# Recurrence and shared MLP: bias of the residual rows added in pairs through the steps, second input product placed ahead of the second step

### What does this kernel compute?

```python
x = x + _L0_ffn_ref(_L0_cond_ref(x, cond_1024, ...), ...)
# layer 1
xW = jnp.einsum('ntd,dh->nth', x, Wx) + b
def step(prev_h, xw):
    next_h = jnp.tanh(prev_h @ Wh + xw)
    return (next_h, next_h)                       # 64 steps, h0 = cond_1024
...
yov = jax.nn.relu(xf @ ow1 + ob1) @ ow2 + ob2     # xf: all rows of h
out = y_tok + yov * (1.0 - vmask)                 # y_tok: the expert's row
...
x = x + out
```

### What was edited?

GpSimd's 32 additions are no longer one loop per quarter of the rows. For each quad it waits for the tanh of the quad's second step (`h_done` at `n * 8 + 4`) and then adds the bias to the two rows with the quad's number; every fourth quad it also waits for its quarter of the load. On TensorE `inputs(1, 1)`, the input product of the second quad, is issued between the first and the second step of quad 0, and no longer at the start of quad 1. Everything else stays.

```diff
@@ gpsimd
         pool.wait_ge(S["rest_loaded"], 64)
-        for n in range(4):
-            pool.wait_ge(x1_loaded[n], 32)
-            with pool.Fori(n * CHUNK, (n + 1) * CHUNK) as j:
-                row = x1_rows[:, bass.ds(j, 1)].rearrange("p a d -> p (a d)")
-                pool.tensor_tensor(row, row, ob2[:], ALU.add).then_inc(S["base_done"], 1)
+        for n in range(QUADS):
+            if n % (QUADS // 4) == 0:
+                pool.wait_ge(x1_loaded[n // (QUADS // 4)], 32)
+            pool.wait_ge(S["h_done"], n * 8 + 4)
+            for j in (2 * n, 2 * n + 1):
+                pool.tensor_tensor(x1_rows[:, j], x1_rows[:, j], ob2[:], ALU.add).then_inc(S["base_done"], 1)
@@ tensor
         def quad(n, u, up=True, down=True):
 
-            inputs(n, u)
+            if not isinstance(n, int) or n > 1:
+                inputs(n, u)
             for i in range(4):
                 step(n, u, i)
@@
         inputs(0, 0)
         for i in range(4):
             step(0, 0, i, i == 0)
+            if i == 0:
+                inputs(1, 1)
         quad(1, 1, down=False)
```

### Where does the old version spend its time?

How to read it: one execution, slowest core, us unless ns; L and a number is a source line. 1 busy time by engine, 2 the same in 40 slices (tenths; PEclk the granted TensorE clock), 3 DMA queues, 4 the chain that set the end, 5 groups by cost and what they waited for, 6 DMA issues and landing times. The chain is left out here.

```text
span 1362.3 us, 42799 instructions
## 1 busy us (share of the span) xinstructions
PE 1240.4 (91%) x17154; PEld 1148.9 (84%) x17154; DVE 784.0 (58%) x1513; ACT 482.5 (35%) x1012; POOL 253.4 (19%) x513
## 2 busy tenths in 40 slices
PE   6599999999999999835899999869999999799997
PEld 4599999999999999734677777669999999798997
DVE  3666666666666666443466666454444443457775
ACT  2133333333333333412344444322222222254553
POOL 0021121221111111112122222160000000024442
PEclk9799999999999999877799999879999999898999
DMA  5201111111111110043555454191111111325550
GB/s 177 49 16 39 42 39 34 33 33 33 33 33 33 33 33 26 28 92 93 132 123 120 102 118 108 41 208 24 27 28 31 31 31 32 117 77 157 170 175 20
DMA packets 96081, 94.50 MB, mean 69 GB/s; under 512 B 21746, under 2 KB 90611, under 8 KB 95824
## 3 DMA queue, kind: packets, MB, share of 16 engines
q1 hardware_dynamic: 92208, 85.81, 24.6%
q0 software_dynamic: 2688, 7.17, 1.8%
q10 hardware_dynamic: 1120, 0.59, 0.2%
HBM read 63.96 MB, written 30.15 MB: 69 GB/s over the span
## 5 line engine op out<-in xcount | busy, mean ns | idle before, releaser
L840 POOL TENSOR_TENSOR pkey<-prob,sm 128x256 f32<-128x256 f32 x128 | 75.2, 614 | 424.0 <-DVE sm L658 424.0
L1592 ACT ACTIVATE fk<-ph,rb 128x64 f32<-128x64 f32 x128 | 34.5, 314 | 173.6 <-PE ph L1499 173.3
L1357 ACT COPY mprobT<-mps 128x512 f32<-128x512 f32 x64 | 37.4, 585 | 125.4 <-PE mps L1200 125.4
L1633 DVE TENSOR_SCALAR fk<-pm,ob 128x256 f32<-128x256 f32 x112 | 49.1, 479 | 47.4 <-PE pm L1516 47.4
L1514 PE MATMUL pm<-h_hi,ew_lo 128*128 128x256 f32 x224 | 66.1, 295 | 8.5 <-DVE h_lo L1638 8.5
L760 ACT ACTIVATE prob<-prob 128x528 f32<-128x528 f32 x64 | 42.6, 665 | 82.0 <-DVE prob L651 82.0
L1499 PEld LDWEIGHTS ph<-fk,wh 128*128 128x128 f32 x512 | 65.7, 197 | 6.0 <-ACT fk L1592 5.1
L1499 PE MATMUL ph<-fk,wh 128*128 128x64 f32 x512 | 66.7, 275 | 4.4 <-ACT fk L1592 4.4
L1142 POOL TENSOR_TENSOR rq<-q_pad,rq_one 16x40 f32<-16x40 f32 x128 | 32.1, 250 | 194.7 <-PE mps L1183 159.5
L1540 PE MATMUL py<-w_hi,hid_lo 128*128 128x256 f32 x224 | 66.6, 298 | 0.0
L1325 DVE TENSOR_TENSOR x<-mps,xb 128x256 f32<-128x256 f32 x32 | 13.6, 425 | 88.7 <-PE mps L1257 81.4
(11 more groups left out here) (340 smaller groups left out, 4306.8 us busy)
## 6 DMA issues: line engine op xcount, KB each, us to landing
fk<-in_L_ffn_w SPq DMA_DIRECT2D x16, 1024.0 KB, 7.6
v_half<-fv_d SPq DMA_DIRECT2D x32, 272.0 KB, 4.3
fv_d<-x1T SPq DMA_DIRECT2D x16, 272.0 KB
xrow<-in_x SPq DMA_DIRECT2D x16, 256.0 KB, 2.6
fq_d<-x1T SPq DMA_DIRECT2D x32, 128.0 KB
fk_d<-x1T SPq DMA_DIRECT2D x32, 128.0 KB
mxrow<-in_x SPq DMA_DIRECT2D x16, 256.0 KB, 4.6
hx_d<-x SPq DMA_DIRECT2D x32, 128.0 KB, 2.9
```

The source lines that it names most:

```text
L840: m = pool.tensor_tensor(pkey[:, SPB * half:SPB * half + SPB, q], prob[u][:, half, q, :, 1 - q:1 - q + L], bc(sm[u][:, half, q], [P, SPB, ...
L1633: dve.tensor_scalar(hid[:, f], pm[i % 2][:, m * 2 * P:(m + 1) * 2 * P], ob1[:, f:f + 1], 0.0, ALU.add, ALU.max).then_inc(mlp["hid_done"], 2)
```

### How fast was the old version?

| | |
|---|---|
| time, median of 3 runs | 1355.9 us (1355.58 to 1360.06) |
| profiled execution, its time | 1364.28 us |
| profiled execution, its span | 1362.3 us |
| mean granted clock of TensorE in it | 0.949 |
| TensorE matmul busy | 1240.4 us (91%) |
| VectorE busy | 784.0 us (58%) |
| ScalarE busy | 482.5 us (35%) |
| GpSimd busy | 253.4 us (19%) |
| residual additions on GpSimd (L1476) | 32, each 717 to 1232 ns, median 722; first start 894.5, last 916.3 us |
| subtraction `h_lo` on VectorE (L1638) | 14, each 681 to 10535 ns, median 683 |
| two hidden activations on VectorE (L1633), at 900.07 us, while GpSimd adds | 0.88 us |
| the same at 939.69 us, when GpSimd is idle | 0.88 us |

### What was expected?

TensorE was taken to bound the recurrence, with only its few holes to win: 8.5 + 2.4 = 10.9 us at the first, 2.3 us at the second, so 1355.9 - 13.2 = 1342.7 us, range 1339.0 to 1347.0.

### What happened to the run time?

Change in run time: -0.67%.

| | before | after |
|---|---|---|
| time, median of 20 runs | 1356.05 us (1350.33 to 1362.10) | 1348.06 us (1343.23 to 1354.23) |
| profiled execution: time, span | 1364.28, 1362.3 us | 1349.21, 1347.3 us |
| mean granted clock of TensorE in it | 0.949 | 0.958 |
| TensorE matmul busy | 1240.4 us | 1233.1 us |

The ratio of after to before is 0.9933, 95% interval 0.9919 to 0.9946: the changed kernel is 0.67% faster, which is 9.1 us of 1356 (7.3 to 11.0). The two profiled spans differ by 15.0 us; the profiled execution of before is slower than all 20 runs, so the spans must be cut into parts before they say anything.

A forecast was written before the change was run, and what follows sets the result against it.

The forecast's parts named there:

- the moved product: Start of the recurrence: moving the 3.07 us second input product ahead of TensorE's 2.79 us wait for the third tanh gains 2.3 us.
- The main cause: First large hole: paced additions let the low-half state subtraction through, ending TensorE's 8.48 us wait; 10.9 us with slow running after.
- The clock behind the wait: Hidden layer after the first hole: TensorE's slow running there, 5.18 us for 24 products against about 2.7, gives 2.4 us more.
- The way to the other side: 14 four-step rounds: scattered adds lock VectorE out by up to 1.4 us each, costing 19.6 us, giving 1362.3 us; thought unlikely.

### Why was the prediction right about the paced additions and wrong about the moved product?

**The outcome.** I predicted 1342.7 us, 13.2 us faster, in a range of 1339.0 to 1347.0 us. The median was 1348.06 us against 1356.05 us, 8.0 us faster and 1.1 us above the range; by the ratio of 0.9933 (0.9919 to 0.9946) the gain is 9.1 us (7.3 to 11.0). Taken from the 1355.9 us that the forecast started from, this ratio gives 1346.8 us, just inside the range. The direction was right, the size too large: 13.2 us forecast, 9.1 us measured.

**The main cause, right.** The gain comes from the paced additions. In the kernel before, GpSimd added the bias to all 32 residual rows in one series. VectorE's subtraction `h_lo`, which reads two operands from SBUF and needs 0.69 us, fell into it and lasted 10.54 us, until the series ended; TensorE waited 8.48 us and then ran at half its clock. With the additions in pairs, `h_lo` takes 0.69 us, and the part of the trace that held this wait, from the second tanh of quad 1 to the first tanh of quad 3, shrinks from 37.30 to 26.33 us, by 10.97 us. I had reckoned 10.9. Pacing the additions alone, with the product left in place, gives 26.34 us there and a ratio of 0.9936; moving the product alone leaves it at 37.37 us; the additions put back into one series inside the changed kernel make it 36.54 us again.

**The clock behind the wait, right.** The first half of the hidden layer after the 8.48 us of idle TensorE ran at granted clock 0.50 (the window from 918 to 922 us), which is 1.2 GHz of 2.4, and what the second part lost beyond the idle time is 10.97 - 8.48 = 2.5 us. I had taken 2.4 us for it; the rows that I read it from give 5.18 - 2.69 = 2.49 us.

**The step that failed: the moved product.** I gave 2.3 us to moving the second input product into the time before a wait, and nothing in the sum to what the clock does to the work behind it. The move itself worked as argued: the product took 1.95 us and not 3.07, and the third tanh came only 0.24 us later, counted from the first matmul of the stage (890.22 with 879.24; before 890.87 with 880.13), as the cast ahead of it, which waited for its load, began 0.23 us later. The first step of the next quad began 2.06 us sooner by the same count, which is most of the 2.3 us. But the start of the stage, from its first matmul to the second tanh of quad 1, took 20.54 us against 20.48 before: the 2.3 us came out as nothing. TensorE idled 2.15 us just ahead of the fourth step, the clock fell to 0.50 at about 890.7 and came back at about 897.5 us, the eight products of that first step took 1.97 us where they had taken 1.00, and the 24 products of the first half of the hidden layer took 4.07 us where they had taken 2.89. Before, the input product had stood in the slow stretch and TensorE was at full clock again when the layer began. All six traces with the product moved and the hole left open show this: the 24 products take 3.86 to 5.19 us; in the two with the product in its old place they take 2.89 and 2.99 us. With the same product computed a second time in that hole, pure added work, the clock stayed at 1.00, those 24 products took 2.94 us, the start 18.07 us, and the kernel ran in 1342.26 us (ratio 0.9888, 0.9853 to 0.9923, from four executions; the interval just overlaps that of the changed kernel). The Trainium skill says in "TensorE: Matmul & The Clock Gate", section "Part 1: The HAM clock gate", that the clock is set by how busy TensorE has been recently; these runs agree, with 1.00 when the hole is filled and 0.50 when it is not.

**What the product is worth stays loose.** Five traces with the product in its new place and the hole left open have a start of 20.54, 22.31, 19.84, 20.65 and 20.84 us, a sixth, with the additions as before, 20.07 us; the two with it in its old place 20.48 and 22.17 us. The start varies by over 2 us from trace to trace, and so do the wait ahead of the fourth step (1.29 to 3.37 us) and the point at which the clock falls. Moving the product alone measured a ratio of 0.9958 (0.9934 to 0.9982), that is 5.7 us, where its trace shows 0.4 us in the start; why the timing gives more is open.

**The gap between the trace and the medians.** The second part differs by 10.97 us in the traces, the medians by 8.0, and the interval of the ratio just reaches 11.0 us. All three profiled executions with the additions in one early series show the lockout, with 10.54, 10.22 and 9.87 us; but nothing shows that every unprofiled execution has it at this length. Four executions with the series put back without a loop took 1364.85, 1368.09, 1340.83 and 1364.13 us, one of them below the changed kernel's median. That, too, is open. The 15.0 us between the profiled spans include 4.1 us outside the stage, which are not the change's.

**The way to the other side.** I named scattered additions that shut VectorE out in every quad, 1362.3 us. It did not happen: after the first pair, which met one `h_lo`, the pairs kept clear of the subtractions, `h_lo` took 0.68 to 0.90 us, and TensorE was busy 100.00 of 100.00 us from 1000 to 1100 us, as before.

**What I did not know when I was right.** I took it that any series of additions holds VectorE off. Twenty additions released later in the stage, which the subtraction met 3.5 us after they began, held it off for one addition only (1.26 us, ratio 0.9917). Met late in a series it was shut out in every trace: 11.6 us into one of 24 additions, with little traffic, until the end (5.57 us, ratio 0.9985), and 17.3 us into one of 30 (6.00 us, ratio 1.0017). The lockout in the kernel before came 12.5 us into its series. The loop does not make it: written out one after another, the additions shut `h_lo` out for 9.87 us. Nor does the DMA traffic: at 245 GB/s two subtractions met at the start of a series lost only 0.83 us.

### What carries over to other kernels?

When GpSimd has many operations on SBUF that nobody needs soon, do not let them run in one series beside VectorE: release one or two at a time where VectorE reads PSUM. An instruction of a constant shape whose maximum in the trace is fifteen times its median is a lead; here it was one row of fourteen, and it lasted 10.54 us. Before counting work moved off a slow stretch of TensorE as a gain, look what will run in that slow stretch instead, as it may be the work that follows; filling the hole before which the clock fell took 2.47 us off the start in the one trace of it, where moving the work alone had taken off nothing.

### What did the runs show of the hardware?

- A VectorE subtraction of two SBUF operands that asks within 6.4 us of the start of back-to-back GpSimd additions gets in after at most one addition (waits of 0.2 to 0.6 us at 0.4 us, there of a pair, and at 0.9 and 3.5 us of a series; the pairs of subtractions for the low part of the hidden activations, `hid_lo`, at 0.3 and from 4.7 to 6.4 us too). One that asks 11.6, 12.3, 12.5, 13.1 or 17.3 us after the start waits for the end of the series, 7 to 14 additions long. The border between was not looked for, and what makes it is not known.
- The Trainium skill says in "SBUF — State Buffer", section "Who interferes with whom", that a VectorE instruction with two SBUF inputs contends with a GpSimd instruction that reads SBUF, and in its section "SBUF: two separate sides" that whichever starts first holds the shared port pair for the whole instruction while the other is blocked. The early cases agree (1.26 us where 0.68 is usual); in the late ones the wait was for the whole series and not for one instruction. The first of these sections also says that a VectorE instruction with at most one SBUF input, outside the 2-port perf modes, does not contend with GpSimd; the hidden activations, which read PSUM, agree: 0.88 us a pair with the additions running or not.
- Repeating 1.95 us of work in a hole of TensorE kept the granted clock at 1.00 where it had fallen to 0.50, and the start of the stage took 18.07 us and not 20.54. The medians are 1342.26 and 1348.06 us, but the intervals of the ratios just overlap.
